# Second attention: the projection of queries moved to the front of its group

### What does this kernel compute?

```python
xn = _layernorm(x)                                   # 112 x 512
q  = (xn @ wq).reshape(112, 16, 128)                 # four groups of 4 heads, 512 columns each
k, v = xn @ wk, xn @ wv                              # 4 heads of 128
def rms_norm(x, w, eps=EPS):
    var = jnp.mean(jnp.square(x), axis=-1, keepdims=True)
    return x * jax.lax.rsqrt(var + eps) * w
def rotate_half(x):
    x1, x2 = jnp.split(x, 2, axis=-1)
    return jnp.concatenate([-x2, x1], axis=-1)
# q, k: rms_norm, then q * cos + rotate_half(q) * sin, and the same for k
# scores of a head: q @ [context keys (375), new keys (112, causal)].T, softmax, @ values
# x = x + concat(heads) @ wo
```

### What was edited?

In each group the projection of the queries of three groups ahead moves from behind the first transposes of slot 0 to the front of the slot, ahead of the turn and the first scores. The ring's order moves with it, and so does ScalarE's copy of the projected tile: it now stands behind the scaling of the head before, and ahead of the copy of the turned queries and of the first Exp. No instruction is added or taken away.

```diff
--- before.py
+++ after.py
@@ -2007,6 +2007,8 @@
                     order.append((name, -b, range(NT if name in ("q0", "q1", "q2", "q3", "xnT", "kn", "vn", "y") else NB)))
                     banks.append(place)
                 if h == 0:
+                    b, j = group(0, g, 3)
+                    fill(act_order, act_banks, f"q{j}", b, 2)
                     b, j = group(0, g, 1)
                     fill(act_order, act_banks, f"qT{j}", b, 3)
                 b, j = head(0, g, h, 0)
@@ -2014,8 +2016,6 @@
                 b, j = head(0, g, h, -2)
                 fill(dve_order, dve_banks, f"pT{j}", b, 4 + j % 2)
                 if h == 0:
-                    b, j = group(0, g, 3)
-                    fill(act_order, act_banks, f"q{j}", b, 2)
                     b, j = group(0, g, 2)
                     rotations.append((f"q{j}", -b))
                 if h == 2:
@@ -2152,6 +2152,9 @@
 
                 for i in range(NB + 2):
                     for g, h in slots:
+                        b, j = group(i, g, 3)
+                        if h == 0 and made_live((b, j)):
+                            project(b, f"q{j}", wq[:, :, j * 512:(j + 1) * 512])
                         b, j = group(i, g, 1)
                         if h == 0 and live((b, j)):
                             k = turn[b, f"q{j}"]
@@ -2174,9 +2177,6 @@
                             transposes(pe, [(dve_ring.bank[f"pT{j}"][0:k, t * T:(t + 1) * T],
                                              prob[:, (NH * b + j) % 3, k0:k0 + k]) for t, (k0, k) in enumerate(KEYS)],
                                        ident).then_inc(dve_ring.sem_filled, 1)
-                        b, j = group(i, g, 3)
-                        if h == 0 and made_live((b, j)):
-                            project(b, f"q{j}", wq[:, :, j * 512:(j + 1) * 512])
                         b, j = group(i, g, -1)
                         if h >= 2 and live((b, j)):
                             cols = slice(j * HD, (j + 1) * HD)
@@ -2241,15 +2241,18 @@
 
                 for i in range(NB + 2):
                     for g, h in slots:
-                        b, j = group(i, g, 1)
-                        if h == 0 and live((b, j)):
-                            drain(b, f"qT{j}", qT[:, j % 2])
                         b, j = head(i, g, h, -1)
                         if live((b, j)):
                             k = NH * b + j
                             act.wait_ge(sem(f"{stage}_inverse"), k + 1)
                             act.activation(prob[:, k % 3, :], prob[:, k % 3, :], ACT.Copy,
                                            scale=inv[:, k % 3:k % 3 + 1]).then_inc(sem(f"{stage}_scaled"), 1)
+                        b, j = group(i, g, 3)
+                        if h == 0 and made_live((b, j)):
+                            keep(b, f"q{j}")
+                        b, j = group(i, g, 1)
+                        if h == 0 and live((b, j)):
+                            drain(b, f"qT{j}", qT[:, j % 2])
                         b, j = head(i, g, h, 0)
                         if live((b, j)):
                             k = NH * b + j
@@ -2258,9 +2261,6 @@
                             act.activation(prob[:, k % 3, :], act_ring.bank[f"s{j}"][0:T, 0:SK], ACT.Exp,
                                            bias=nmax[:, k % 3:k % 3 + 1], scale=rq[:, (NG * b + g) % 3, h:h + 1],
                                            accum_out=total[:, g % 2, h:h + 1]).then_inc(act_ring.sem_drained, 1)
-                        b, j = group(i, g, 3)
-                        if h == 0 and made_live((b, j)):
-                            keep(b, f"q{j}")
                         b, j = group(i, g, 2)
                         if h == 0 and live((b, j)):
                             squares(b, f"q{j}")
```

### What does the profiler show before the change?

How to read it: one execution, slowest core, us unless ns; L and a number is a source line. 1 busy time by engine, 2 the same in 40 slices (tenths; PEclk the granted TensorE clock), 3 DMA queues, 4 the chain that set the end, 5 groups by cost and what they waited for, 6 DMA issues and landing times.

```text
span 2038.2 us, 28628 instructions
## 1 busy us (share of the span) xinstructions
PE 1935.4 (95%) x10106; PEld 1097.5 (54%) x10130; DVE 1271.9 (62%) x2673; ACT 867.6 (43%) x1943; POOL 320.8 (16%) x594
## 2 busy tenths in 40 slices
PE   8999999999999897999999999999889989989999
PEld 3444444445666443555555555566544455557665
DVE  4988776668221684775666578588656577873221
ACT  4454533322111363554545456455532255653331
POOL 3443222433000211110111011011100000000000
PEclk9999999999999999999999999999999987999999
DMA  8777544875532502111111130220000332310000
GB/s 277 233 208 236 181 144 160 272 221 146 181 121 76 205 34 65 49 49 49 44 49 44 45 127 28 85 86 23 21 17 11 121 122 86 101 61 9 7 11 16
DMA packets 117823, 204.77 MB, mean 100 GB/s; under 512 B 49746, under 2 KB 80466, under 8 KB 111455
## 3 DMA queue, kind: packets, MB, share of 16 engines
q1 hardware_dynamic: 115091, 165.19, 26.4%
q0 software_dynamic: 2592, 37.75, 4.9%
HBM read 136.90 MB, written 49.50 MB: 91 GB/s over the span
## 4 chain that ended last, share of the span: by engine, by line
PE 81%; DVE 12%; ACT 3%; issue 3%; DMA 1%; POOL 0%; SPq 0%; DVEq 0%; ACTq 0%
PE psum L131 54%; PE psum L124 10%; PE psum L3263 5%; PE psum L2192 5%; PE psum L2148 5%; PE psum L1637 1%; DVE R L1813 1%; PE psum L3068 1%; DVE R L1812 1%; DVE small L3141 1%; ACT R L798 1%; DMA R<-in_knot 1%; DVE R L3146 0%; DVE WK L1803 0%; PE psum L601 0%
## 5 line engine op out<-in xcount | busy, mean ns | idle before, releaser
L131 PE MATMUL psum<-R,WK 128*125 128x512 f32 (+9 forms) x2580 | 937.6, 510 | 30.7 <-DMA WK<-in_ctxT 7.9
L131 PEld LDWEIGHTS psum<-R,WK 128*125 128x125 f32 (+4 forms) x2594 | 423.7, 172 | 433.2 <-issue 344.0
L124 PE MATMUL psum<-small,WK 112*125 112x112 f32 (+6 forms) x2128 | 290.4, 269 | 42.4 <-DVE WK L2332 6.3
L124 PEld LDWEIGHTS psum<-small,WK 112*125 112x125 f32 (+6 forms) x2128 | 235.9, 156 | 150.2 <-issue 90.3
L2258 ACT ACTIVATE WK<-psum,small 112x487 f32<-112x487 f32 x128 | 96.9, 757 | 72.9 <-DVE small L2350 63.1
L324 POOL TENSOR_SCALAR small<-small 112x1 f32<-112x1 f32 (+1 forms) x60 | 21.0, 349 | 679.0 <-DVE small L318 678.9
L131 PE MATMUL psum<-WK,R 128*32 128x128 f32 (+2 forms) x1496 | 122.5, 342 | 4.7 <-ACT WK L3099 1.8
L131 PE MATMUL psum<-X,WK 128*112 128x375 f32 (+1 forms) x512 | 126.5, 369 | 0.1
L131 PEld LDWEIGHTS psum<-X,WK 128*112 128x112 f32 x512 | 86.2, 176 | 72.5 <-issue 36.4
L131 PE MATMUL psum<-R 128*128 128x224 f32 (+2 forms) x448 | 117.6, 417 | 1.4 <-ACT R L1324 1.4
L2347 DVE TENSOR_TENSOR psum<-psum,R 112x112 f32<-112x112 f32 x128 | 35.0, 273 | 120.2 <-PE psum L131 120.2
(11 more groups left out here) (264 smaller groups left out, 2556.3 us busy)
## 6 DMA issues: line engine op xcount, KB each, us to landing
R<-in_wf POOLq DMA_DIRECT2D x12, 2048.0 KB, 9.3
d_w<-R POOLq DMA_DIRECT2D x6, 2048.0 KB, 14.9
R<-d_w SPq DMA_DIRECT2D x6, 2048.0 KB, 9.3
WK<-in_ctxT SPq DMA_DIRECT2D x24, 500.0 KB, 7.2
d_v<-WK SPq DMA_DIRECT2D x48, 250.0 KB
d_k<-R SPq DMA_DIRECT2D x48, 250.0 KB, 7.1
R<-in_wq SPq DMA_DIRECT2D x7, 1024.0 KB, 9.1
R<-in_wo SPq DMA_DIRECT2D x6, 1024.0 KB, 16.9
```

Of the source, the lines that this page charges most:

```text
L124: ins = pe.transpose(dst, src, idn[0:k, 0:k])
L131: ins = pe.matmul(dst, lhs, rhs, start=k == 0, stop=k == len(pairs) - 1)
```

### How long did it take before?

| | |
|---|---|
| median of 3 runs | 2043.72 us (2037.06 to 2044.75) |
| the profiled execution | 2039.99 us, span 2038.2 us |
| PE busy | 1935.4 us, 95% |
| DVE busy | 1271.9 us, 62% |
| ACT busy | 867.6 us, 43% |
| granted TensorE clock, mean | 0.98 |
| chain that ended last | PE 81%, DVE 12%, ACT 3%, issue 3% |

### What happened to the run time?

The edit cost 0.91% of the run time.

The changed kernel took 2061.04 us (median of 5 runs, 2058.91 to 2063.75), the kernel before 2044.75 us beside it (median of 5 runs, the three above among them, 2037.06 to 2047.76). The ratio is 1.0091, with a 95% interval of 1.0076 to 1.0107: about 18.6 us slower (15.5 to 21.9). The two medians alone lie 16.3 us apart.

What follows compares the result with a forecast made beforehand. TensorE was taken to bound the kernel, busy for all 100 us from 900 to 1000. Losses of some 4 and 10 us less 1.4 us gain made 12 to 13 us, discounted to a forecast of 2053 us (2040 to 2061).

Steps and rivals of the forecast that it cites:

- the key rotation: In every fourth group VectorE's three steps of 0.69 us precede the reciprocal: about 1.7 us lost, six times, 10 us.
- discount: Cut from the summed loss of 12 to 13 us, as slacks of a few tenths of a microsecond may absorb part.
- the early groups: Five groups early in the stage, without output projection, wait 1.1 us each for scaled probabilities: some 4 us more than before.
- a path of 3.6 and 2.1 us against 2.5 and 1.9 us on TensorE: Scores to scaled probabilities 3.6 us, key rotation 2.1; TensorE has transposes and score products 2.5, output projection 1.90 between.
- the gain of 1.4 us while the stage fills: Moved projection (3.61 us) fills TensorE's gaps of 4.34 and 1.59 us; key rotation still holds the next turn, so only 1.4.
- The rival: ScalarE's query copy no longer delays scaling, VectorE's backlog drains, only fill gains show: about 2038 us; no separate chance given.

### Why the prediction of 2053 us (2040 to 2061) was too low

The forecast was slower by about 9 us. The kernel took 2061.04 us, just above the range, and was slower by about 18.6 us by the ratio (16.3 by the medians). 16.1 us of it lie in the stage of the change. Most of that is the key rotation, which was forecast. Of the 7 us by which the forecast fell short of the stage's loss, 3.6 are a discount, 1.4 a gain that did not come, about 1.4 too little for the early groups and 1.5 a longer stretch at half clock in the one profiled execution, less 0.9 by which the rotation was put too high. Point by point:

- **Main cause, forecast and shown: the key rotation.** With the projection moved to the front, nothing on TensorE covered VectorE's key rotation any more, and it cost about 9 of the 16.1 us that the stage lost. The forecast said that in every fourth group the rotation (three steps of 0.69 us) would stand between the first scores and the reciprocal, and cost about 1.7 us six times, 10 us. Measured: in each of five later batches TensorE waited 1.00 us for the first head's scaled probabilities, and the pipeline took 70.26 us for a batch where it had taken 68.99; in the first batch the wait was 1.94 us and the value products behind it ran at half speed, 3.24 instead of 1.7 us. With the rotation moved one slot earlier in the changed kernel the period fell to 68.93 us, the stage from 550.7 to 540.4 us, and the ratio from 1.0091 to 1.0036. By that run the rotation is worth 6.3 us from the third iteration on (446.8 against 440.6 us) and 2.8 us in the fourth group ahead of that (from the third scores of the group to the third iteration 23.9 against 20.7 us, less 0.4 us of a longer wait for those scores). The size of 1.7 us did not follow from the forecast's own terms: a path of 3.6 and 2.1 us against 2.5 and 1.9 us on TensorE leaves 1.3 us, and 1.27 us per batch was measured. The sum of 10 came out near 9 because the group in the first batch cost more. The same move of the rotation in the kernel before gained nothing (ratio 1.0026), so it does repair what the change did.
- **A step that failed: the gain of 1.4 us while the stage fills.** The forecast let the moved projection fill gaps of 4.34 and 1.59 us and counted 1.4 us for it. The projection did fill the gap of 4.34 us. But the next turn needs the keys, whose rotation ended no sooner, and TensorE idled 3.69 us for it; the next projection then waited 0.77 us for its PSUM bank, which the projection of values had just used. With the full change and only the key rotation moved, the second scores of the next iteration's first group came 33.65 us after the first transposes of the stage, against 33.55 us in the kernel before; with the first iteration in the old order they came after 33.66 us. There is no gain.
- **The loss in early groups had the wrong wait, and was too small.** The forecast had five groups without output projection wait 1.1 us each for the scaled probabilities, some 4 us more than before; about 5.4 us are left for them of the stage's 16.1 when the rotation's 9.1, the 1.5 of the longer stretch at half clock and the 0.1 of the fill are taken off. No run tested this part by itself; the waits are read from the trace. What TensorE waited for was the first head's Exp, since the third head's scores go into the PSUM bank of the first: 1.38 us once and about 0.54 us in each of five later groups, with 0.18 us behind it. And the projection, now first, also waited 1.08 us once for ScalarE's copy of the turned tile. With the change made only from the third iteration on, the 8.8 us lost up to there fell to 0.6.
- **The step that failed by most: the discount.** The forecast's terms added up to 12 to 13 us, a time of 2056 us; they were cut to 9 because slacks of a few tenths of a microsecond might absorb part. Nothing was absorbed: the stage alone lost 16.1 us.
- **Left out: time behind the stage.** By the ratio the change cost 2.5 us more than the stage lost, by the medians 0.2, so for this kernel such a loss is not shown. For two others it is: with the rotation alone moved in the kernel before, the stage was 0.9 us longer and the whole 5.3 us (2.9 to 7.8); with the rotation moved and the projection in front from the third iteration on, 2.5 and 8 us (4.7 to 11.2). In single traces the stages behind, whose instructions and main waits are the same, lasted 554.3 us before, 560.0 us with the rotation alone moved, and 561.5 us with the change. TensorE was busy 6.2 and 8.8 us longer there for the same instructions, at a mean granted clock of 0.93 instead of 0.94. So it is the clock; why its low stretches move, and how much of that is chance, stays open.
- **The rival** was that VectorE's backlog drains in time, that ScalarE's copy of projected queries no longer holds the scaling, and that only the gains show, 2038 us. The copy indeed no longer holds it, but VectorE now does: where the kernel before waited 0.72 us for the scaled probabilities, the changed one waited 1.94 us. The Trainium skill, "PSUM — Partial Sum Buffer", section "Engine vs sequencer instructions", says that the queues of ScalarE and VectorE are strictly first in, first out. The trace agrees: in the changed kernel the first head's Exp and the read of its sum were over by 1131.4 us, but the reciprocal began at 1132.99 us, behind the last rotation step, which had begun at 1132.38.

### What carries over to other kernels?

A long matmul group between a producer and its user is cover for the vector engines: before moving it, take the distance on TensorE from the first scores to the first use of their result, here 7.67 us before and 4.2 us after, and lay the whole queue of the slower engine against it, with every instruction that stands ahead of the one waited for, here 5.4 us. Filling an idle gap early in a stage gains only if the step behind the gap does not wait for something else. Where an order must change, move the long vector work to the new cover as well; here moving the key rotation by one slot gave back more than half of the stage's loss.

### What did the runs show of the hardware?

- A single wait of 1.00 us cost 1.27 us in the period. Part of the rest is that the matmuls behind it start slower (0.68 instead of 0.59 us for four transposes); part, that without a wait a group begins before the one ahead of it ends (0.82 us behind scores that last 0.99). A wait of 1.94 us was followed by a stretch at half clock: 0.89 granted from 850 to 860 us and 0.94 from 860 to 870, with the value products at 3.24 us. It came again with the projection in the old order in the first iteration alone: a wait of 1.94 us at the same place, then a granted clock of 0.77 from 855 to 860 us. With ScalarE's squares one slot later the wait there was 1.44 us, and the clock stayed at 1.00. In the kernel before, waits of 1.59 and 1.00 us were followed by full clock. The Trainium skill, "TensorE: Matmul & The Clock Gate", section "What's actually happening", names 1.2 GHz as the clock of an idle TensorE and 2.4 GHz as the full one; the halved speed of the products agrees.
- After the same gap of about 3.7 us, the same projection took 4.71, 4.82 and 6.31 us in single executions of three kernels that are alike up to there, against 3.67 us at full clock: how long the low clock lasts differs from one execution to the next by more than a microsecond.
- Eight kernels that differ only in one stage ran the stages behind it in 552.5 to 569.2 us, one execution of each, at mean granted clocks of 0.95 to 0.91. The kernel before alone took 2034.86 to 2047.90 us in 27 runs, with clocks of 0.984 to 0.977. So a difference of under 0.3% in the total can't be put down to the stage that was changed; the length of the stage in the trace, whose period agreed within 0.1 us among the kernels of one order, can.
